# Combine weights one slot sooner, norms ahead of other work, and the loop's statistics on VectorE

### What is the reference?

```python
x = x + jnp.tanh(g_xattn[0]) * _wkv(time_decay, time_first, _layernorm(x), ctx_2048)
h = _layernorm(x)
probs = softmax(h @ gate_weight.T)                 # 32 experts
topv, topi = top_k(probs, 8)                       # normed, cut at TAU, normed again -> combine
for w_gu, w_d, c_e in experts:                     # INTER = 96
    g, u = split(h @ w_gu.T)
    acc += (silu(g) * u) @ w_d.T * c_e[:, None]
x = x + jnp.tanh(g_ffn[0]) * acc
```

### Which lines change?

Eight edits of order and placement; what is computed stays, except that the variance of some norms is now found by the VectorE statistics instructions in place of two ScalarE passes.

- The transposition and the copy of group 0's combine weights move from slot -2 to -3, and `dve_h` follows a plain rule (unit `m + 3` in slot `m`), so units 0, 1 and 2 are scaled in slots -3, -2 and -1; `dve_low` of units 0 and 1 moves to slot -1.
- In the loop, `dve_stats1` (first norm, pairs 4 to 7) takes the place of `act_stats1`, four slots sooner (three for odd pairs), and `dve_stats2` now serves every pair; `act_stats2` is gone. `pool_scale1` moves with the statistics.
- On ScalarE the second norm and its high half come ahead of the first norm in a slot.
- The low half of weight unit 4 goes from GpSimd to VectorE, and `weight_high(4)` behind the norm and the high half of pair 0.
- In the opening on VectorE, the reciprocal of pair 1 is cut in two with `dve_x_low(0)` in between, and the products and weight halves are in another order.
- The scan of pair 2 starts four slots sooner.
- The waits of GpSimd's low halves on `sums_ready` go up by one, since `dve_inverse` now runs once more.

```diff
--- before.py
+++ after.py
@@ -28,7 +28,7 @@
 WT_COLS = 2 * KH * P + C
 WRING = 4
 
-POOL_LOWS = (0, 1, 2, 3, 4, 11, 12, 18, 19)
+POOL_LOWS = (0, 1, 2, 3, 11, 12, 18, 19)
 
 
 PAIR = 2
@@ -97,8 +97,7 @@
         rs1, rs2 = sb("rs1", [P, NP, PAIR, 1]), sb("rs2", [P, NP, PAIR, 1])
         nm1, nm2 = sb("nm1", [P, NP, PAIR, 1]), sb("nm2", [P, NP, PAIR, 1])
         less1, less2 = sb("less1", [P, NP, PAIR, 1]), sb("less2", [P, NP, PAIR, 1])
-        tot1, tot2 = sb("tot1", [P, NP, PAIR, 1]), sb("tot2", [P, NP, PAIR, 1])
-        dev1, dev2 = sb("dev1", [P, NP, PAIR, 1]), sb("dev2", [P, NP, PAIR, 1])
+        tot1, dev1 = sb("tot1", [P, NP, PAIR, 1]), sb("dev1", [P, NP, PAIR, 1])
         unread = sb("unread", [P, PAIR, C], F16)
 
         par = sb("par", [P, 8])
@@ -280,10 +279,6 @@
             act.wait_ge(x_loaded[p], 16)
             act_stats(act, ch, x_nat[:, p % XRING], p, tot1, less1, dev1, var1_ready)
 
-        def act_stats2(act, ch, p):
-            act.wait_ge(nat_ready, p + 1)
-            act_stats(act, ch, tail_at(p).rearrange("p (s c) -> p s c", c=C), p, tot2, less2, dev2, var2_ready)
-
         def act_norm1(act, p):
             act.wait_ge(nm1_ready, p + 1)
             if p >= 2:
@@ -366,10 +361,10 @@
             act_stats1(act, ch, 3)
             act_norm1(act, 2)
             act_norm1(act, 3)
-            weight_high(act, 4)
             act_norm2(act, 0)
             act_exp(act, 2)
             act_x_high(act, 0)
+            weight_high(act, 4)
             weight_high(act, 5)
             act_silu(act, 0, 0)
             weight_high(act, 6)
@@ -389,7 +384,7 @@
                     act_route_exp(act, g)
                 if (p := pair_at(m, None, 1, 8)) is not None:
                     act_exp(act, p)
-                if m == -2:
+                if m == -3:
                     act_comb(act, 0)
                 if (g := routed_at(m, 3)) is not None:
                     act_comb(act, g)
@@ -397,16 +392,12 @@
                     act_silu(act, *unit)
                 if 0 <= m + 1 < NU:
                     act_high(act, m + 1)
-                if (p := pair_at(m, None, -3, -2)) is not None and p > 3:
-                    act_stats1(act, ch, p)
-                if (p := pair_at(m, None, -1, 0)) is not None and p > 3:
-                    act_norm1(act, p)
-                if (p := pair_at(m, 12, 10, None)) is not None:
-                    act_stats2(act, ch, p)
                 if (p := pair_at(m, 15, 13, 21)) is not None:
                     act_norm2(act, p)
                 if (p := pair_at(m, 16, 14, 22)) is not None:
                     act_x_high(act, p)
+                if (p := pair_at(m, None, -1, 0)) is not None and p > 3:
+                    act_norm1(act, p)
                 if OPEN <= m + 10 < NJ:
                     weight_high(act, m + 10)
 
@@ -419,12 +410,10 @@
             nc.gpsimd.tensor_tensor(nm[:, p], less[:, p], rs[:, p], ALU.mult).then_inc(done, 1)
 
         def pool_scale1(pool, ch, p):
-            pool_rsqrt(pool, ch, p, ve1, rs1, less1, nm1, var1_ready, nm1_ready, dev1 if p > 1 else None)
+            pool_rsqrt(pool, ch, p, ve1, rs1, less1, nm1, var1_ready, nm1_ready, dev1 if p in (2, 3) else None)
 
         def pool_scale2(pool, ch, p):
-            pool_rsqrt(pool, ch, p, ve2, rs2, less2, nm2, var2_ready, nm2_ready,
-                       dev2 if p > 1 and p % 2 == 0 else None,
-                       1.0 / (XSCALE * XSCALE))
+            pool_rsqrt(pool, ch, p, ve2, rs2, less2, nm2, var2_ready, nm2_ready)
 
         def pool_weight_low(pool, j):
             pool.wait_ge(wh_ready, j + 1)
@@ -459,19 +448,16 @@
             pool_scale2(pool, ch, 0)
             pool.wait_ge(sums_ready, 3)
             pool_weight_low(pool, 2)
-            pool.wait_ge(sums_ready, 4)
             pool_weight_low(pool, 3)
-            pool.wait_ge(x2_ready, 2)
-            pool_weight_low(pool, 4)
             pool_scale2(pool, ch, 1)
             for m in range(-OPEN, NU):
-                if (p := pair_at(m, None, -3, -2)) is not None and p > 3:
+                if (p := pair_at(m, None, -7, -5)) is not None and p > 3:
                     pool_scale1(pool, ch, p)
                 if (p := pair_at(m, 8, None, 15)) is not None and p < 4:
-                    pool.wait_ge(sums_ready, KH * p + 1)
+                    pool.wait_ge(sums_ready, KH * p + 2)
                     pool_weight_low(pool, 11 if p == 2 else 18)
                 if (p := pair_at(m, 9, None, 16)) is not None and p < 4:
-                    pool.wait_ge(sums_ready, KH * p + 2)
+                    pool.wait_ge(sums_ready, KH * p + 3)
                     pool_weight_low(pool, 12 if p == 2 else 19)
                 if (p := pair_at(m, 12, 10, 19)) is not None:
                     pool_scale2(pool, ch, p)
@@ -519,8 +505,8 @@
             ch.link(nc.vector.scalar_tensor_tensor(now, now, c_in[:, kh:kh + 1], F[:, p % 2, kh, :, 1:], ALU.mult,
                                                    ALU.add))
 
-        def dve_inverse(dve, ch, kh):
-            den = G[:, kh, 0:PAIR, 0:T]
+        def dve_inverse(dve, ch, kh, batches=slice(0, PAIR)):
+            den = G[:, kh, batches, 0:T]
             nc.vector.sem_inc(sums_ready, 1)
             ch.link(nc.vector.reciprocal(den, den))
 
@@ -640,20 +626,22 @@
             dve_scan(dve, ch, 1, 1)
             dve_sums(dve, ch, 1, 0)
             dve_sums(dve, ch, 1, 1)
-            dve_inverse(dve, ch, 0)
+            dve_inverse(dve, ch, 0, slice(0, 1))
             dve_x_low(dve, 0)
+            dve_inverse(dve, ch, 0, slice(1, PAIR))
             dve_inverse(dve, ch, 1)
             dve_mix(dve, ch, 0)
             dve_mix(dve, ch, 1)
             dve_residual(dve, 1)
             dve_prod(dve, 0, 0)
+            dve_weight_low(dve, 4)
+            dve_stats2(dve, ch, 1)
             dve_prod(dve, 1, 0)
-            dve_stats2(dve, ch, 1)
+            dve_prod(dve, 2, 0)
+            dve_prod(dve, 3, 0)
             dve_weight_low(dve, 5)
-            dve_prod(dve, 2, 0)
+            dve_prod(dve, 4, 0)
             dve_weight_low(dve, 6)
-            dve_prod(dve, 3, 0)
-            dve_prod(dve, 4, 0)
             dve_x_low(dve, 1)
             dve_weight_low(dve, 7)
             dve_prod(dve, 5, 0)
@@ -670,11 +658,13 @@
                     dve_route_logits(dve, ch, g)
                 if (p := pair_at(m, 17, 15, 23)) is not None:
                     dve_x_low(dve, p)
+                if m == -1:
+                    dve_low(dve, 0)
                 if (unit := projected_at(m)) is not None:
                     dve_prod(dve, *unit)
-                if 1 <= m + 1 < NU:
-                    if m == 0:
-                        dve_low(dve, 0)
+                if m == -1:
+                    dve_low(dve, 1)
+                if 2 <= m + 1 < NU:
                     dve_low(dve, m + 1)
                 if (g := routed_at(m, 0)) is not None:
                     dve_route_weights(dve, ch, g)
@@ -684,15 +674,10 @@
                     dve_route_spread(dve, ch, g)
                 if OPEN <= m + 9 < NJ and m + 9 not in POOL_LOWS:
                     dve_weight_low(dve, m + 9)
-                if m == -1:
-                    dve_h(dve, 0)
-                    dve_h(dve, 1)
-                if m == 0:
-                    dve_h(dve, 2)
                 if (p := pair_at(m, None, 2, 9)) is not None:
                     dve_values(dve, ch, p, 0)
                     dve_values(dve, ch, p, 1)
-                if (p := pair_at(m, 5, 3, 11)) is not None:
+                if (p := pair_at(m, 1, 3, 11)) is not None:
                     dve_scan(dve, ch, p, 0)
                 if (p := pair_at(m, 6, 4, 12)) is not None:
                     dve_scan(dve, ch, p, 1)
@@ -707,9 +692,11 @@
                     dve_mix(dve, ch, 0)
                     dve_mix(dve, ch, 1)
                     dve_residual(dve, p)
-                if (p := pair_at(m, None, None, 19)) is not None:
+                if (p := pair_at(m, 12, 10, 19)) is not None:
                     dve_stats2(dve, ch, p)
-                if 3 <= m + 3 < NU:
+                if (p := pair_at(m, None, -7, -5)) is not None and p > 3:
+                    dve_stats1(dve, ch, p)
+                if 0 <= m + 3 < NU:
                     dve_h(dve, m + 3)
             dve_evacuate(dve, NG - 1)
 
```

### What did one profiled run look like?

The page is one execution under the profiler, slowest core; times in us unless marked ns, Lnnn a source line. Parts: engine busy times, 40 slices in busy tenths (PEclk is TensorE's granted clock), DMA queues, the critical chain, the costliest instruction groups (busy, mean ns, idle before and its releaser), DMA issues.

```text
span 436.2 us, 5644 instructions
## 1 busy us (share of the span) xinstructions
PE 398.0 (91%) x2032; PEld 195.7 (45%) x2032; DVE 311.8 (71%) x564; ACT 207.6 (48%) x404; POOL 40.0 (9%) x61
## 2 busy tenths in 40 slices
PE   2159959999989999999989999999999999999996
PEld 1038824444435444444435444444444444444442
DVE  5997699999845888688636889678756664445555
ACT  5984657665369426433369435443245323332232
POOL 3553003121120000000100000000000000000000
PEclk9999989999989999999999999999999999999999
DMA  8724422336000010000000001000000010000001
GB/s 263 245 74 141 151 72 72 110 110 214 3 0 2 0 50 0 2 0 1 2 0 2 0 5 45 1 2 1 2 0 2 0 48 2 0 3 0 0 2 48
DMA packets 11452, 18.23 MB, mean 42 GB/s; under 512 B 1184, under 2 KB 7328, under 8 KB 11424
## 3 DMA queue, kind: packets, MB, share of 16 engines
q1 hardware_dynamic: 11136, 17.83, 12.6%
q10 hardware_dynamic: 288, 0.04, 0.1%
HBM read 15.77 MB, written 2.10 MB: 41 GB/s over the span
## 4 chain that ended last, share of the span: by engine, by line
PE 74%; DVE 13%; ACT 7%; issue 3%; POOL 1%; DMA 1%; DVEq 0%; ACTq 0%
PE ps_gate L775 24%; PE ps_up L775 24%; PE ps_acc L800 23%; DVE h_lo L436 2%; DVE hidden L585 2%; DVE w_lo L577 2%; DVE G L525 2%; ACT w_stage L265 1%; DVE G L519 1%; ACT w_hi L263 1%; DVE hidden L592 1%; DVE G L514 1%; ACT unread L274 1%; PE ps_h L746 1%; ACT xn L311 1%
## 5 line engine op out<-in xcount | busy, mean ns | idle before, releaser
L334 ACT ACTIVATE hidden<-ps_gate 128x512 f32<-128x512 f32 (+1 forms) x104 | 58.6, 564 | 195.2 <-PE ps_gate L775 194.9
L585 DVE TENSOR_TENSOR hidden<-hidden,ps_up 128x512 f32<-128x512 f32 (+1 forms) x104 | 66.9, 645 | 107.1 <-PE ps_up L775 93.9
L800 PE MATMUL ps_acc<-h_hi,w_hi 128*128 128x512 f16 x192 | 73.6, 383 | 5.7 <-DVE h_lo L436 4.7
L775 PE MATMUL ps_gate<-xn_hi,w_hi 128*128 128x512 f16 (+1 forms) x208 | 75.8, 364 | 2.2 <-DVE xn_lo L538 1.6
L775 PE MATMUL ps_up<-xn_hi,w_hi 128*128 128x512 f16 (+1 forms) x208 | 76.2, 366 | 0.0
L775 PE MATMUL ps_up<-xn_hi,w_lo 128*128 128x512 f16 (+1 forms) x208 | 76.2, 366 | 0.0
L775 PE MATMUL ps_up<-xn_lo,w_hi 128*128 128x512 f16 (+1 forms) x208 | 76.2, 366 | 0.0
L775 PE MATMUL ps_gate<-xn_lo,w_hi 128*128 128x512 f16 (+1 forms) x208 | 76.1, 366 | 0.0
L775 PE MATMUL ps_gate<-xn_hi,w_lo 128*128 128x512 f16 (+1 forms) x208 | 76.0, 366 | 0.0
L800 PE MATMUL ps_acc<-h_lo,w_hi 128*128 128x512 f16 x192 | 73.4, 382 | 0.0
L800 PE MATMUL ps_acc<-h_hi,w_lo 128*128 128x512 f16 x192 | 73.3, 382 | 0.0
(11 more groups left out here) (112 smaller groups left out, 357.2 us busy)
## 6 DMA issues: line engine op xcount, KB each, us to landing
w_stage<-in_weights SPq DMA_DIRECT2D x24, 384.0 KB, 3.0
x_nat<-in_x SPq DMA_DIRECT2D x8, 256.0 KB, 4.4
ctxT<-in_ctx SPq DMA_DIRECT2D x8, 256.0 KB, 5.1
xT<-in_xt SPq DMA_DIRECT2D x8, 256.0 KB, 5.3
out_y<-xT SPq DMA_DIRECT2D x8, 256.0 KB, 2.1
gate_w<-in_gate ACTq DMA_DIRECT2D x1, 32.0 KB, 2.8
par<-in_params ACTq DMA_DIRECT2D x1, 4.0 KB, 2.4
```

The source lines that it names most:

```text
L334: nc.scalar.activation(hidden[:, n % HRING, columns(half)], ps_gate[:, e % 2, 0:width(half)], ACT.Silu, scale=GU_UNSCALE).then_inc(silu_re ...
L585: nc.vector.tensor_tensor(h, h, ps_up[:, e % 3, 0:width(half)], ALU.mult).then_inc(prod_ready, 1)
L775: last = nc.tensor.matmul(acc, w[:, j, col], xx[:, kh, tok], start=(kh == 0 and i == 0), stop=(kh == KH - 1 and i == 2))
L800: last = nc.tensor.matmul(ps_acc[:, m, :], w[:, j, col], h[:, n % SRING, :], start=(j == 0 and i == 0), stop=(j == NJ - 1 and i == 2), ski ...
```

### How fast was the old version?

| | |
|---|---|
| time, median of 3 runs | 437.83 us (437.72 to 438.18) |
| span of the profiled execution | 436.2 us |
| its own time | 438.0 us |
| TensorE busy | 398.0 us (91%) |
| VectorE busy | 311.8 us (71%) |
| ScalarE busy | 207.6 us (48%) |
| GpSimd busy | 40.0 us (9%) |
| chain that ended last | PE 74%, DVE 13%, ACT 7%, issue 3%, POOL 1%, DMA 1% |
| matmul of 512 columns in full flow, start to start | 0.216 us |

### What did the forecast say?

TensorE was taken to set the time from the loop on, with VectorE limiting what is kept. First down product 3.5, norm holes 5.2 and opening 0.3 made 9 us, so 429 us; range 425.5 to 433.5 us, faster 0.9.

### Faster or slower?

New time over old: 0.9894, so faster.

The kernel after takes 433.18 us (433.08 to 433.81) against 437.90 us for the kernel before (median of four): ratio 0.9894, 95% interval 0.9877 to 0.9912. It is 4.7 us (1.1%) faster, inside the range that was given, at about half of the forecast gain of 9 us.

A forecast was written before the change was run, and what follows sets the result against it.

The forecast's parts named there:

- Both holes go, 5.2 us: TensorE's two 1.96 us waits before second norms' transpositions: both go, with a clock dip (1.8 us); 5.2 of 5.7 us counted.
- The first down product starts 3.5 us sooner, and about 1 us of idling stays: At TensorE's 4.53 us wait for the low half of h: product starts 3.5 us earlier, about 1 us idling stays.
- VectorE limits what is kept; I keep 3.5 of the 6 us: After the first down product: VectorE, busy 9.90 of 10 us, limits the gain there; 3.5 of 6 us kept.
- the work moved ahead of 56 us (2.5 us): On VectorE: two scalings and a scan move into its idle time before 56 us, set against its added norms.
- One more second norm and two first norms, 3.6 us: Work added to VectorE before 120 us: one second norm (1.2 us) and two first norms (1.2 us each).
- The opening gains 0.3 us, as the second pair's norm holds it: Opening: half-sized reciprocal frees the first projection about 1 us sooner, but the second pair's norm holds it; 0.3 us at most.
- The way to the other side: VectorE, full between 60 and 118 us, can't take 3.6 us more; late low halves, falling clock: 440 us; slower 0.06.

### Why was the prediction right in sign and range, and where its sum failed?

The main cause of the gain is that two holes of 1.96 us each in TensorE's work, before the transpositions of the second norm of pairs 3 and 5, shrank to 1.21 and 0 us, and with the first of them a fall of the clock went (1.7 us). In the traces this is 4.6 us of the lead of 5.3 us. Putting ScalarE's statistics behind the norm in the slots they share, and doing nothing else, gave the same time as the whole change: 432.71 us against 433.18 us. That the gain is half of the forecast 9 us has its cause between 60 and 110 us, where all that was won at the first down product went again.

- **"Both holes go, 5.2 us."** Near in sum, 4.6 us in the trace. Wrong in what does it: the forecast gave it to the statistics leaving ScalarE and to the norm coming first. The reordering in the diff puts the second norm ahead of the first norm, and these two never stand in one slot (slots 9, 15, 31, 39, 55 and 63 against 17, 18, 41 and 42), so that edit has no effect. Moving the statistics to VectorE works, but less well than leaving them on ScalarE behind the norm: with the statistics moved alone the kernel took 435.75 us, with their order changed alone 432.71 us. In the kernel after the norm of pair 3 still comes 1.21 us late, since GpSimd takes the first norm of pair 5 ahead of it and waits for its statistics until 117.18 us, when those of pair 3 had been there since 115.89 us. With the statistics back on ScalarE, and GpSimd's order with them, that wait was gone; which of the two did it was not tried alone.
- **"The first down product starts 3.5 us sooner, and about 1 us of idling stays."** Right: it starts 4.66 us sooner in the trace, 1.2 us of that from the opening, and waits 1.05 us. With the shorter wait the low clock behind it went as well, which makes 5.0 us at the next projection.
- **"VectorE limits what is kept; I keep 3.5 of the 6 us."** This is the term that failed: nothing was kept. The limit was named, its size was not: all of the 5.0 us won at the first down product was given back by 109 us, and 0.5 us on top. VectorE was busy 9.7 to 9.9 us of every ten from 60 to 110 us. TensorE's lead over the kernel before (6.19 us, with the 1.2 us of the opening) came down to VectorE's own, which was 3.94 us at its largest; that took 2.25 us. The other 3.3 us went as VectorE's lead shrank to 0.68 us. One added block of statistics took 1.21 us of it. About 2.0 us went to VectorE operations that wait while GpSimd makes a weight half, 1.44 us of it at 65 us, where one took 2.13 us in place of 0.69. The sum had no term for these. With the weights moved alone, and so no added statistics, only 1.3 of the 5.0 us were kept, and with the statistics on ScalarE in the full change again 1.3. Two more VectorE operations of 0.87 us between 78 and 95 us cost TensorE 1.74 us by 109 us, one for one. Two fewer between 58 and 62 us brought 1.55 us, but not one for one: VectorE idled 1.55 us of them away, and the gain came because its low half now started 0.01 us ahead of GpSimd and wasn't held up. I had set the work moved ahead of 56 us (2.5 us) off against the price as if it were a gain of TensorE.
- **"One more second norm and two first norms, 3.6 us."** The total came out, but not as three blocks that each cost their length. With the statistics back on ScalarE the kernel took 429.60 us, so moving them cost 3.6 us of the change (ratios to the kernel before 0.9814 and 0.9894, the intervals 0.9799 to 0.9828 and 0.9877 to 0.9912). In the traces 1.7 us of it lie before 109 us, where one block costs its 1.21 us and the rest is a longer delay of VectorE beside GpSimd; 1.4 us lie at the norm of pair 3, 1.21 us of it the wait behind GpSimd's order; and 0.4 us lie behind TensorE's last matmul. No run tells the two first norms' blocks from that order. The blocks beyond 130 us (second norm of pairs 4 and 6, first norm of pairs 6 and 7) cost nothing in the trace: TensorE's lead stays 3.12 us and then 5.31 us to its last matmul.
- **"The opening gains 0.3 us, as the second pair's norm holds it."** Too small: in the trace it is 1.2 us. The norm came 1.2 us sooner too (its transposition at 37.37 against 38.55 us), since VectorE's statistics ended 0.1 us sooner and GpSimd's steps between them and the norm took 1.0 us in place of 2.0. But executions with the old opening differ by 1.4 us at its end, so the size is loose, and no run changed the opening alone.
- **The way to the other side, that VectorE can't take the 3.6 us**, did come about in part: moving the statistics cost 3.6 us and not eleven, since the waits for VectorE were of 0.2 to 1.6 us, and no fall of the clock followed them.

What stays open: no run changed only the meetings of VectorE and GpSimd, or only the order of pairs 3 and 5 on GpSimd, or only the opening; their prices are read from the traces. How much the fall of the clock after a wait of 1.96 us costs is open too.

### What carries over to other kernels?

A gain ahead of a stretch in which another engine is full is capped by that engine's own lead; so follow its operations in both traces, and look for those that take longer than others of their kind, before counting the hole as won. Work added where it has no idle time costs its length, and work taken away where it can only wait brings nothing by itself. When a trial brings the forecast size, still look in its trace whether it came the forecast way. When an engine with idle time is late for one step, first look at what stands ahead of that step in its list: here one step moved down in ScalarE's list did more than moving the work to the busier VectorE did, and with the rest of the change it was worth 3.6 us. And write out in which slots two steps really meet, before crediting their order with anything.

### What did the runs show of the hardware?

- A wait of 4.53 us in TensorE came with a low clock in all three kernels that had it (granted clock 0.85, 0.72 and 0.83 in the window from 60 to 70 us), and a wait of 1.05 us in none of the five. After a wait of 1.96 us it was not the same from case to case: at 124.5 us in the kernel before eight matmuls followed each other at 0.38 to 0.43 us in place of 0.216, which is 1.7 us, after the wait at 224 us none did, and with the weights moved alone neither of the two holes had it in the profiled execution. The times don't settle what such a fall costs: of twenty executions of the kernel before, timed beside the runs above, seven with a mean clock of 0.996 took 436.9 to 437.4 us and thirteen with 0.991 or 0.992 took 437.8 to 438.4 us, 0.8 us apart by their medians, while with the weights moved alone two executions at 0.996 took 437.9 and 438.2 us and seven at 0.999 to 1.0 took 434.8 to 435.7 us. Only the profiled executions show where the clock fell.
- A VectorE operation that reads two SBUF tensors took 2.13 us in place of 0.69 when GpSimd's subtraction of 1.64 us had started 0.05 us before it. When it started 0.01 us first, it took 0.68 us, and GpSimd's subtraction took 2.17 us. VectorE's reciprocal of one tensor ran beside GpSimd in the kernel before at its usual 1.75 us.
